# A reordered opening of a fused attention and ternary feed-forward kernel, with a second buffer for the replaced rows of odd tiles

## The edit

The change is to the "first" body, and to the second body's one total of the gate weights. In the opening, odd tiles' replaced rows go to a new place over `TU` (`replaced_rows`), so `replace` waits only for `select` two tiles back; on DVE `replace` of tiles 1 and 3 stands ahead of the `select` of tiles 0 and 2, and the difference step leaves `slots` and follows `replace` (for tile 0 it precedes it). The low halves of the probabilities of tiles 1 to 3 move from POOL to DVE (two operands, no scale), and tile 3's halves get a buffer over `TU`. The split of `Wo`'s low half on DVE goes behind the last tile's probabilities, and `wo(0)`, `wo(1)` become `wo_first(0)`, which does all products with the high half of `Wo` for both tiles and then those with its low half. Pieces of `W_up` are loaded ahead of the first transposes, DVE sums pieces 2, 3, 14 and 15 in place of 0 and 1, and ACT takes 0 and 1 early. Of the next chunk's rows, tile 0 goes ahead of V's second copies on ACT and tiles 1 to 3 behind them, with the same order on POOL. The total of the gate weights on PE moves from ahead of `wo(2)` to behind the next chunk's first projection.

```diff
@@ -269,8 +269,8 @@
-ASUM_DVE = (0, 1)
-ASUM_ACT = (16, 17, 18, 19) + tuple(range(2, 16)) + tuple(range(20, 24))
+ASUM_DVE = (2, 3, 14, 15)
+ASUM_ACT = (0, 1, 16, 17, 18, 19) + tuple(range(4, 14)) + tuple(range(20, 24))
 TERN_ORDER = (0, 8, 1, 9, 4, 12, 2, 10, 5, 13, 3, 11, 6, 14, 7, 15, 22, 23, 16, 17, 20, 21, 18, 19)
@@ -300,6 +300,12 @@
     return x_in if is_last else x1
+def replaced_rows(kind, t):
+    if kind == "first" and t % 2:
+        return tu32[:, 2 * D:2 * D + H * LW].rearrange("p (h l) -> p h l", h=H)
+    return Lr
@@ -315,6 +321,8 @@
         return row[:, :, :].rearrange("p a d -> p (a d)").bitcast(F16).rearrange("p (s d) -> p s d", s=2)
+    if kind == "first" and t == 3:
+        return tu32[:, 0:2 * D].bitcast(F16).rearrange("p (s d) -> p s d", s=2)
     return halves[:, :, :]
@@ -345,7 +353,7 @@
-    return (ring[:, 3, 0:1], ring[:, 0, 0:1], ring[:, plans["second"][("S", 0, 0)][0], 0:1])[w]
+    return (ring[:, 3, 0:1], ug[:, 3, 0:1], ring[:, plans["second"][("S", 0, 0)][0], 0:1])[w]
@@ -381,14 +389,15 @@
     sp.dma_start(raw_v, Wv).then_inc(wv_loaded, 16)
+    load_ffn(0, Wu, 0, 1)
     for t in range(TT):
...
             sp.dma_start(raw_o, Wo).then_inc(wo_loaded, 16)
-            load_ffn(0, Wu, 0, 1)
-    load_ffn(0, Wu, 2, 3, 4)
+            load_ffn(0, Wu, 2)
+    load_ffn(0, Wu, 3, 4)
     for t in range(TT):
@@ -550,8 +559,6 @@
                     wait(pe, x_t[s], i - 1, 32, 32)
-                if kind == "second":
-                    pe.wait_ge(tern_step, 2)
             project(0, ring[:, bank, :], m, True).then_inc(q_done, 1)
@@ -636,6 +643,26 @@
                             last.then_inc(vw_done, 1)
+        def wo_first(t):
+            for n in (t, t + 1):
+                bank_of("WO", 0, n)
+            wait(pe, l_ready, i, 8, 6 if t < 2 else 8)
+            for low in range(2):
+                if low and t == 0:
+                    pe.wait_ge(wt_lo[2], KD)
+                for n in (t, t + 1):
+                    if low == 0 and t == 0 and n == 0:
+                        pe.wait_ge(wt_hi[2], KD)
+                    for k in range(KD):
+                        if low == 0 and n == t:
+                            wait(pe, (va_lo, a_lo)[t // 2], i, KD, k + 1)
+                        for a in range(1 if low else 2):
+                            last = pe.matmul(ring[:, plan["WO", 0, n][0], :], qaT[a][:, k, n * P:(n + 1) * P], wT[2][low][:, k, :],
+                                             start=(low == 0 and k == 0 and a == 0), stop=(low == 1 and k == KD - 1))
+                    if low:
+                        last.then_inc(wo_done, 1)
@@ -715,13 +742,10 @@
             weigh_half(0)
-            wo(0)
-            wo(1)
+            wo_first(0)
             wait(pe, l_ready, i, 8, 8)
...
             weigh_half(1)
-            wait(pe, y_ready, i, TT, 1)
-            total(weight_sum(1), tot[:, 1:2], tot_ready, 2, tota_ready)
             wo(2)
@@ -729,6 +753,9 @@
                 q(m)
+                if kind == "second" and m == 0:
+                    wait(pe, a32_ready, j, KD, KD)
+                    total(weight_sum(1), tot[:, 1:2], tot_ready, 2, tota_ready)
         logits_after = (8, 12) if kind == "second" else (6, 10)
@@ -810,7 +837,7 @@
             elif kind == "first":
-                act.wait_ge(asum_done, ASUM_ACT.index(2 * NPIECE - 1) + 1)
+                act.wait_ge(asum_done, ASUM_ACT.index(13) + 1)
             elif nxt:
@@ -854,6 +881,8 @@
+            if n == 0:
+                wait_p(act, 0, TT)
             act.wait_ge(rounded, after_tern(n))
@@ -940,7 +969,9 @@
                 wait(act, p_t[t % 2], i, 32, 16)
-            elif t:
+            elif kind == "first" and t == 2:
+                wait(act, p_t[0], i, 32, 16)
+            elif t and kind != "first":
                 wait_p(act, i, t)
@@ -996,8 +1027,10 @@
                 s1_rows(0, t)
+            abs_sum(0)
             weights_hi(0)
             latL_hi()
+            abs_sum(1)
             for m in range(KD):
@@ -1012,51 +1045,47 @@
             abs_sum(17)
+            abs_sum(18)
+            logits(2)
+            probs_hi(0)
             exp4(1)
-            probs_hi(0)
-            logits(2)
-            abs_sum(18)
-            weights_hi(2)
             exps(1)
             abs_sum(19)
-            abs_sum(2)
-            abs_sum(3)
+            weights_hi(2)
+            logits(3)
+            probs_hi(1)
             exp4(2)
+            exps(2)
             abs_sum(4)
             abs_sum(5)
-            probs_hi(1)
-            logits(3)
-            abs_sum(6)
-            abs_sum(7)
-            exps(2)
-            abs_sum(8)
+            probs_hi(2)
             exp4(3)
...
             vw_half(1, 0)
+            exps(3)
             vw_half(2, 0)
             vw_half(3, 0)
-            probs_hi(2)
-            exps(3)
+            abs_sum(6)
+            probs_hi(3)
+            abs_sum(7)
+            abs_sum(8)
             abs_sum(9)
             abs_sum(10)
-            abs_sum(11)
-            abs_sum(12)
-            probs_hi(3)
             s1_rows(1, 0)
-            s1_rows(1, 1)
-            abs_sum(13)
-            abs_sum(14)
-            abs_sum(15)
             vw_half(0, 1)
...
             vw_half(3, 1)
+            s1_rows(1, 1)
             s1_rows(1, 2)
             s1_rows(1, 3)
+            abs_sum(11)
+            abs_sum(12)
+            abs_sum(13)
             sign(0)
             t2_rows(0, 0)
+            t2_rows(0, 1)
             sign(8)
-            t2_rows(0, 1)
             return
@@ -1264,24 +1293,21 @@
             normalise(1)
-            probs_lo(1)
             shift(2)
             normalise(2)
+            shift(3)
             for m in range(KD):
                 low_a_half(m, 0)
-            shift(3)
-            probs_lo(2)
+            normalise(3)
             ln1_rstd_of(1)
-            normalise(3)
             rstd_y(0)
-            probs_lo(3)
             rstd_y(1)
             s1_lo(1, 0)
-            s1_lo(1, 1)
-            rstd_x(0, 0)
-            rstd_x(0, 1)
             for m in range(KD):
                 low_a_half(m, 1)
+            rstd_x(0, 0)
+            s1_lo(1, 1)
+            rstd_x(0, 1)
             s1_lo(1, 2)
@@ -1396,8 +1422,8 @@
         dve.wait_ge(asum_done, max(ASUM_ACT.index(n) + 1 for n in pieces if n in ASUM_ACT))
-        if w == 0:
-            dve.wait_ge(own_asum, len(ASUM_DVE))
+        if w < 2:
+            dve.wait_ge(own_asum, 2 * w + 2)
         dve.reduce_sum(tot[:, w:w + 1], asum[:, NPIECE * w:NPIECE * w + NPIECE], AX.X).then_inc(tot_ready, 1)
@@ -1511,6 +1537,10 @@
             dve.memset(v8[:, t % 2, :, TOPK:8], PAD).then_inc(v8_ready, 1)
+            if kind != "first":
+                top_differences(t)
+        def top_differences(t):
             wait(dve, recip_ready, i, TT, t - 1)
@@ -1518,14 +1548,14 @@
             wait(dve, v8_ready, i, TT, t + 1)
-            wait(dve, p_raw, i, TT, t)
+            wait(dve, p_raw, i, TT, t - 1 if kind == "first" else t)
             if ffn and t == 0 and b == 0:
...
             for h in range(8 * b, 8 * b + 8):
-                last = dve.match_replace(Lr[:, h, :], v8[:, t % 2, h, :], Lb[:, t % 2, h, :], HIT)
+                last = dve.match_replace(replaced_rows(kind, t)[:, h, :], v8[:, t % 2, h, :], Lb[:, t % 2, h, :], HIT)
             if b:
@@ -1540,11 +1570,15 @@
             buf = Lb[:, t % 2, :, 0:NL]
-            dve.scalar_tensor_tensor(out=buf, in0=Lr[:, :, 0:NL], scalar=HIT, in1=buf,
+            dve.scalar_tensor_tensor(out=buf, in0=replaced_rows(kind, t)[:, :, 0:NL], scalar=HIT, in1=buf,
                                      op0=ALU.is_equal, op1=ALU.mult).then_inc(p_raw, 1)
...
             wait(dve, p_hi, i, TT, t + 1)
+            if kind in POOL_LO:
+                half = prob_halves(kind, t)
+                dve.tensor_tensor(half[:, 1, :], Pb, half[:, 0, :], ALU.subtract).then_inc(p_lo, 1)
+                return
             dve.scalar_tensor_tensor(out=halves[:, 1, :], in0=Pb, scalar=PS, in1=halves[:, 0, :],
@@ -1665,22 +1699,25 @@
             dve.tensor_reduce(mg[:, 2:3], mx[:, 3:6], AX.X, ALU.max).then_inc(mg_ready, 1)
-            abs_sum(0)
-            abs_sum(1)
+            abs_sum(2)
+            abs_sum(3)
             powers(1)
...
             slots(0)
+            top_differences(0)
             replace(0, 0)
...
             sums(0)
-            select(0)
             slots(1)
...
             replace(1, 1)
+            top_differences(1)
+            select(0)
             weights_lo(1)
+            latV_lo()
             maxes(2, 0)
@@ -1688,35 +1725,41 @@
             replace(2, 1)
-            latV_lo()
-            weights_lo(2)
+            top_differences(2)
             maxes(3, 0)
             maxes(3, 1)
-            sums(2)
-            select(2)
+            probs_lo(1)
             slots(3)
...
             replace(3, 1)
+            top_differences(3)
+            sums(2)
```

(22 more changed lines are left out.)

## The computation

```python
x = x + layernorm(attn(layernorm(x)))      # x: (2, 2048, 512)
x = x + layernorm(ffn(layernorm(x)))

def attn(h):                               # D=512, H=16 heads of 32, L=64 latent keys, K=4
    Q, V = h @ Wq.T + bq, h @ Wv.T + bv
    logits = einsum('bhtd,lhd->bhtl', Q, latent) / sqrt(32)
    top, idx = top_k(logits, 4)
    weighted = einsum('bhtk,bhtkd->bhtd', softmax(top), latent_h[idx])
    return (weighted + V) @ Wo.T + bo

def ffn(h):                                # D=512, E=2048
    wu, wg, wd = ternary(W_up), ternary(W_gate), ternary(W_down)
    return (silu(h @ wu.T) * (h @ wg.T)) @ wd.T

def ternary(w):
    scale = mean(abs(w)) + 1e-8
    return clip(round(w / scale), -1, 1) * scale
```

## Baseline

| | |
|---|---|
| median of 3 runs | 1038.93 us (1038.67 to 1039.82) |
| time of the profiled execution | 1039.3 us |
| its span in the trace | 1037.5 us |
| PE busy | 966.8 us (93%) |
| DVE busy | 730.3 us (70%) |
| ACT busy | 516.5 us (50%) |
| POOL busy | 543.1 us (52%) |
| granted PE clock, mean | 0.98 |
| PE busy by fortieth of the span (25.9 us each), in tenths | 2 3 7 4, then 9 in nearly all |

### One profiled run, no edit

How to read it: one execution, slowest core, us unless ns; L and a number is a source line. 1 busy time by engine, 2 the same in 40 slices (tenths; PEclk the granted TensorE clock), 3 DMA queues, 4 the chain that set the end, 5 groups by cost and what they waited for, 6 DMA issues and landing times.

```text
span 1037.5 us, 17909 instructions
## 1 busy us (share of the span) xinstructions
PE 966.8 (93%) x5738; PEld 470.3 (45%) x5738; DVE 730.3 (70%) x2662; ACT 516.5 (50%) x805; POOL 543.1 (52%) x453
## 2 busy tenths in 40 slices
PE   2374999999999999999999999999999999999997
PEld 2331544445444454445444454445444454445443
DVE  7886799456993779846994768936896669845433
ACT  4877886445444455245444445344553454423430
POOL 2576446654665546554565446654465546643330
PEclk9786999999999999999999999999999999999999
DMA  8945503433123311243013321244022321212001
GB/s 257 394 104 92 164 1 81 101 86 100 22 31 92 82 61 28 52 103 95 11 38 86 76 82 21 41 104 109 10 41 61 91 42 21 41 41 62 1 1 41
DMA packets 149331, 76.91 MB, mean 74 GB/s; under 512 B 135825, under 2 KB 135825, under 8 KB 148113
## 3 DMA queue, kind: packets, MB, share of 16 engines
q1 hardware_dynamic: 149264, 76.18, 29.6%
HBM read 34.21 MB, written 8.39 MB: 41 GB/s over the span
## 4 chain that ended last, share of the span: by engine, by line
PE 67%; DVE 12%; ACT 6%; POOL 5%; issue 5%; DMA 3%; SPq 0%; DVEq 0%; ACTq 0%; POOLq 0%
PE ug L677 35%; PE ug L696 14%; PE ring L543 10%; PE ring L655 5%; PE ring L591 2%; DVE Lr L1528 1%; POOL halves L1247 1%; DVE stx L1636 1%; DVE v L1506 1%; DVE halves L1486 1%; DVE ugt L1491 1%; DVE row L1613 1%; DVE x L1633 1%; DMA X1T<-halves 1%; DVE sty L1616 1%
## 5 line engine op out<-in xcount | busy, mean ns | idle before, releaser
L1224 POOL TENSOR_TENSOR hT<-ugt,hT 128x512 f16<-128x512 f32 x128 | 167.1, 1305 | 164.0 <-ACT hT L986 164.0
L677 PE MATMUL ug<-X1T,TU 128*128 128x512 f16 (+1 forms) x1152 | 245.1, 356 | 7.4 <-DVE ugt L1496 4.3
L677 PE MATMUL ug<-X1T,TG 128*128 128x512 f16 (+1 forms) x1152 | 244.8, 355 | 0.0
L696 PE MATMUL ug<-TD,hT 128*128 128x512 f16 x960 | 210.9, 379 | 0.9 <-ACT TD L867 0.9
L973 ACT ACTIVATE ugt<-ug,cu 128x512 f32<-128x512 f32 x128 | 87.9, 687 | 202.4 <-PE ug L677 201.5
L677 PEld LDWEIGHTS ug<-X1T,TU 128*128 128x128 f16 x1152 | 110.1, 98 | 117.3 <-issue 5.9
L677 PEld LDWEIGHTS ug<-X1T,TG 128*128 128x128 f16 x1152 | 112.7, 98 | 108.6
L1491 DVE SCALAR_TENSOR_TENSOR ugt<-ugt,ug 128x512 f32<-128x512 f32 x128 | 87.3, 682 | 98.4 <-ACT ugt L973 97.2
L696 PEld LDWEIGHTS ug<-TD,hT 128*128 128x128 f16 x960 | 93.3, 98 | 115.8 <-issue 3.0
L1528 DVE MATCH_REPLACE8 Lr<-v,Lb 128x68 f32<-128x68 f32 x512 | 102.3, 211 | 0.0
L1496 DVE SCALAR_TENSOR_TENSOR ugt<-ugt,ug 128x512 f32<-128x512 f32 x128 | 87.9, 687 | 4.4
(11 more groups left out here) (198 smaller groups left out, 1479.1 us busy)
## 6 DMA issues: line engine op xcount, KB each, us to landing
out_dram<-Lr SPq DMA_DIRECT2D x32, 256.0 KB, 3.1
x_in<-in_x SPq DMA_DIRECT2D x7, 1024.0 KB, 5.3
x<-in_x SPq DMA_DIRECT2D x28, 256.0 KB, 3.3
PT<-in_Wd SPq DMA_DIRECT2D x8, 512.0 KB, 7.6
hT<-in_Wu SPq DMA_DIRECT2D x4, 512.0 KB, 10.0
hT<-in_Wg SPq DMA_DIRECT2D x4, 512.0 KB, 15.2
x_in<-in_Wd SPq DMA_DIRECT2D x4, 512.0 KB, 5.3
x_in<-in_x SPq DMA_DIRECT2D x4, 256.0 KB, 4.5
```

What stands on the lines that cost most here:

```text
L677: last = pe.matmul(ug[:, 2 * (e % 2) + s, cols], w[:, k, e * P:(e + 1) * P], X1T[:, b, k, cols], start=(k == 0 and b == 0), stop=(k == KD ...
L696: last = pe.matmul(down_bank(kind, t), hT[:, a, e, t * P:(t + 1) * P], td[:, e, :], start=(first and e == of[0] and a == 0), stop=(final a ...
L1224: pool.tensor_tensor(hT[:, 1, e, :], ugt[:, 2 + e % 2, :], hT[:, 0, e, :], ALU.subtract).then_inc(h_lo, 1)
```

## Timing with the edit

The edit cost 0.55% of the run time.

The changed kernel takes 1044.25 us in the median (1043.72 to 1048.39, 7 runs), against 1038.67 us for the kernel before in the same job (1038.54 to 1039.82, 7 runs). The ratio is 1.0055 with a 95% interval of 1.0045 to 1.0065, so it is slower by about 5.7 us. The profiled execution took 1046.37 us, with a span of 1044.6 us, 7.1 us more than before.

The account below looks back on a forecast made before the run. In the first 120 us PE was taken to be held by waits, chiefly 12.2 us for tile 3's transposed probabilities, not to be the limit. Terms -9 +1.5 -0.5 +1 = -7 gave 1032.0 us, range 1027.0 to 1038.5.

Parts of the forecast that it names:

- the wait of 12.2 us for the transposed probabilities of tile 3: PE's wait in the first 120 us before the second output projection, where the prediction looked for the gain.
- the way to the other side: Strongest case against: late first projection, Wo's late low half and later gate scale hold PE's lower clock; near 1041; slower 0.10.
- The delay of the first projection: On PE: 1 MB of up weights loaded ahead of the first transposes delays the first projection by 2 to 3 us.
- Tile 3 sooner by 8 to 10 us: Tile 3's chain up to its transposed probabilities, before landing near 89.9 us, lands 8 to 10 us sooner; -9 in sum.
- 0.5 a tile: Low halves of the probabilities, moved from POOL to DVE, take about 0.5 us less a tile.
- Wo's low half gives back 1 to 2 us: Split behind tile 3 on DVE, it holds PE's first output projections to about 78 us; +1.5 in the sum.
- The next projections 6 to 8 us sooner: On PE, the next chunk's projections, which waited for transposed rows until 102.41, begin 6 to 8 us sooner.
- The forecast gain of 7 us: Whole kernel: the terms sum to -7 us, giving 1032.0 us; faster 0.83, same 0.07, slower 0.10.
- The gate scale costs 1 us: Behind 117 us on ACT: the gate weights' scale comes later relative to the projections; +1 in the sum.
- the sum: The prediction's total over its terms for the whole kernel: -9 +1.5 -0.5 +1 = -7 us.
- V's weights sooner by up to 1 us: V's low weights reach PE at most 1 us sooner, as only the wait ahead of one selection goes.
- The loads ahead of the first transposes: 1 MB of up weights loaded early, in the opposing case delaying the first projection by 2 to 3 us.

## Review

### Why the prediction was wrong

**The main cause.** Three pieces of work had been put later: on DVE the split of Wo's low half, behind the last tile's probabilities; on PE the total of the gate weights, behind the next chunk's first projection; on ACT and POOL the second tile of the next chunk's rows, behind V's second copies. With the last two put back (the total with the sums it needs) the kernel was still slower, 1.0033 times the kernel before. With Wo's split moved ahead as well it was level, 0.9998 (0.9988 to 1.0007). So the three together are the whole loss. Beside the other two, moving the split of Wo's low half is worth 3.6 us; moved alone in the changed kernel it returned 1.9.

What joins them is the layer norm of the first two output tiles, whose rows were read at 85.42 in place of 77.57, 7.85 us late. Work that stood behind its steps waited with it, needed or not: POOL stood idle 7.99 us in front of a power of that layer norm (the inverse root of its variance), and the low half of the next chunk's first rows, whose input was ready at 85.6, began behind it at 89.94. With the other two put back, moving Wo's split brought the gate weights' total from 97.95 to 94.63 and the next projections from 105.52 to 102.32, 3.3 and 3.2 us, and the kernel 3.6 us. The total behind the next chunk's first projection put the gate scale, a rounding and a sign ahead of the transposes of the feed-forward's rows (issued at 112.55 in place of 101.06).

Wo's split does not explain all of the 7.85 us. PE began the first output projection 3.19 us later (73.33 in place of 70.14), before it needed Wo's low half, because the low halves of V's rows came later from POOL. It then waited 3.68 us for Wo's low half. And it now does the products of both tiles with Wo's high half before any with the low half. No run put the first or the third of these back, and in the kernel that is level with the one before the first output rows still came at 83.11.

**What was right.** The prediction named the wait of 12.2 us for the transposed probabilities of tile 3 as the place of the gain. The wait did vanish, and the second output projection ended 1.8 us sooner (99.26 in place of 101.07). It also named, as the way to the other side, Wo's late low half and the later gate scale together with the lower clock, and gave it 1041 us. Both were at work, and were dearer than that. The delay of the first projection, which it had put beside them, did not come.

**Tile 3 sooner by 8 to 10 us: mis-sized.** Its transpose was issued at 80.87 in place of 84.56, 3.7 us sooner. More than half of the head start was lost on the way. Its replacement on DVE was done at 65.97 in place of 70.77, 4.8 us sooner; the subtraction on POOL was 2.9 us sooner, the exponential on ACT and the selection on DVE 2.1 us. Selection of tile 2, its normalising, then subtraction, exponential and selection of tile 3 in the changed kernel:

```profile
66.43 1.16 DVE L1573 SCALAR_TENSOR_TENSOR Lb<-Lr,Lb 128x1024 f32<-128x1024 f32 x1
...
67.78 1.90 POOL L1247 TENSOR_TENSOR p<-Lb,r4p 128x1024 f32<-128x1024 f32 x1
69.64 1.93 POOL L1235 TENSOR_TENSOR Lb<-Lb,v 128x1024 f32<-128x1024 f32 x1
...
72.45 1.04 ACT L960 ACTIVATE Lb<-Lb 128x1024 f32<-128x1024 f32 x1
...
73.52 1.37 DVE L1573 SCALAR_TENSOR_TENSOR Lb<-TU,Lb 128x1024 f32<-128x1024 f32 x1 [0.86 <-ACT Lb L960]
```

and subtraction and exponential of tile 3 in the kernel before:

```profile
72.53 1.94 POOL L1206 TENSOR_TENSOR Lb<-Lb,v 128x1024 f32<-128x1024 f32 x1
...
74.50 1.06 ACT L931 ACTIVATE Lb<-Lb 128x1024 f32<-128x1024 f32 x1 [1.73 <-POOL Lb L1206]
```

The subtraction stands on POOL behind tile 2's normalising, which waits for tile 2's selection, and that stands on DVE behind tile 3's replacement, where the change had put it. On ACT copies of V's rows stand ahead of the exponential. The rest of the 3.7 us is shorter passes: the selection took 1.37 us in place of 2.05, and the low half on DVE 1.23 in place of 2.13 on POOL, 0.9 us where the prediction had estimated 0.5 a tile. That the other two engines' order took this head start is read from the traces; no run changed it.

**Wo's low half gives back 1 to 2 us: mis-sized, and its reach was missed.** I had PE held to about 78 us. The split began at 80.71 and ended at 83.4, so PE was held to 83.50. More important, I priced it as PE's time alone, and it also delayed the layer norm of tiles 0 and 1, with all that stood behind its steps.

**The next projections 6 to 8 us sooner: the step that failed.** The forecast gain of 7 us rests on this step. They started 2.82 us later. I took their start to follow from the end of the output projection. It follows from the later of that and the transposed rows, and the diff itself had put three of the four row tiles behind V's second copies, where before it was two. Before, rows and projection were done within 1.3 us of each other, so nothing gained on the one could count without the other. In the changed kernel PE waited 5.97 us for the rows. With the second row tile alone put back it waited 2.6 us, the projections started at 103.12 in place of 105.23, and the kernel took 1.0026 times the time before in place of 1.0055, about 3 us less.

**The gate scale costs 1 us: mis-sized.** With the total (and the sums it needs) put back, and nothing else, the kernel took 1042.35 us, 1.0025 times the kernel before, against 1.0055: about 3 us. In the trace, 1.5 us of this is the wait for the feed-forward's transposed rows (2.33 in place of 0.84). The rest goes with the place of PE's idle time: it then lies ahead of the output projection, and the next projections run at a granted clock of 1.00 in place of 0.83.

**The clock was left out of the sum.** After the 5.9 us of idle time the same four projections took 12.6 us at a mean granted clock of 0.83, against 10.4 us at 1.00: 2.2 us. The Trainium skill, "TensorE: Matmul & The Clock Gate", Part 1, says that the clock is set by how busy PE has been recently, and the trace agrees: the same work ran at 1.00 right behind other work, and behind the idle time at 0.52 up to 109.6 us and then at 1.00.

**V's weights sooner by up to 1 us: wrong, and small.** PE began V's projections at 51.82, 0.8 us later than before (51.05). Without the wait ahead of the selection the split of V's low weights on DVE started 0.9 us sooner (43.75 in place of 44.62), but its four pieces took 7.92 us in place of 6.27, beside three passes of POOL over 128x1024 in place of two.

**The loads ahead of the first transposes: no cost.** The first projection began at 18.71 (before: 18.94), so the 2 to 3 us that the prediction feared there did not come.

**Where the forecast gain went.** In the kernel that is level with the one before, tile 3's probabilities cost a wait of 2.8 us in place of 12.2, and PE waits 6.9 us for the gate weights' total instead. What that kernel keeps of the change, the second buffer, the low halves on DVE, the earlier loads and the new order of the first output projection among it, is together worth nothing that could be measured. Not tried was a kernel with these and with the chain of the first two output tiles made shorter, for one with the subtraction for tile 3 back behind the low halves of V's rows on POOL, so whether they would pay then is open. Open too is what the second row tile is worth by itself once the other two are undone.

### What to carry to other kernels

When a change shortens the wait of one engine, find the second input of the next thing that engine does: if the two inputs were ready within a microsecond or two of each other, the gain is bounded by the other, and the diff may have moved it. When a step is put later on one engine, follow what depends on its result into the programs of all engines, as an unrelated step may stand behind the first one that waits. Two runs that each undo one part can each return half of a loss and still share a cause (here 3 us each and 2.3 us together), so undo the parts together before adding them up.

### What the runs showed of the hardware

The split of Wo's low half on DVE (128x512, fp32 to fp16, two SBUF tensors read) took 742 to 743 ns a piece with POOL idle. Moved to a place beside POOL's passes over 128x1024 its four pieces took 739 to 2417 ns each, 6.46 us together in place of 2.73. So the 3.36 us of idle time on DVE into which I moved it was no room for 2.73 us of work. The Trainium skill, "SBUF — State Buffer", "SBUF: two separate sides", says that a DVE instruction with two SBUF inputs and a GpSimd instruction that reads SBUF lock a shared port for a whole instruction, and the other "fully blocks". The trace is in line with it: the longest piece took 1.7 us more than one with POOL idle, less than one whole pass, and POOL's two passes took 2.23 and 2.38 us there, in place of 1.90 and 1.93 in the changed kernel. That a lock is what lengthened them is not shown by a run.
